# Graph attention on Trainium2: the last graph's three last tiles as f16 halves, and its closing steps in halves

### What does this kernel compute?

```python
Wh = jnp.einsum('bnf,of->bno', h, W)
ei = Wh @ a1
ej = Wh @ a2
att = ei[:, :, None] + ej[:, None, :]
att = _bn(att, g1, b1)
att = jnp.where(att >= 0, att, ALPHA * att)
att = _bn(att, g2, b2)
att = jax.nn.softmax(att, axis=2)
att = att * adj
h_prime = jnp.einsum('bij,bjo->bio', att, Wh)
h_prime = _bn(h_prime, g3, b3)        # mean and variance over graphs and nodes
return jax.nn.elu(h_prime)
```

### What was edited?

For graph 15 alone, tiles 5, 6 and 7 are multiplied as f16 halves too. The halves of their `wh` are made on the chip (`late_high` on ScalarE, `late_low` on VectorE) in a buffer of row logits that is free by then. The masked tiles get their halves by `high` and `low`, and in the last tile the three products of each half of 512 columns are put together, so that a half is finished ahead of the other. The inverses are spread by transpositions instead of multiplications with a unit matrix, and ahead of tile 6 instead of ahead of tile 7. `norm` and `squares` of graph 15 run in halves of 512 columns. The sums over graphs 0 to 14 are added up ahead of the end (`early_sums`). The squares of graph 14 move ahead of `high(15, 7)`, and the mask of tile 7 comes ahead of the inverse. The core of the diff:

```diff
...
@@ -1278,6 +1278,7 @@
     LATE_STORES = {(0, 0): 10, (0, 3): 11, (1, 3): 12, (1, 5): 13}
     FIRST_EARLY = 4
     CENTRED = KD + 1
+    LATE_SPLIT = (5, 6, 7)
...
+        sum3, square3 = sb("c_sum3", [P, KD, B], F32), sb("c_square3", [P, KD, B], F32)
+        late_wh = ahead["eb"][(B - 2) % 2][:].bitcast(F16)[:, 0:2 * len(LATE_SPLIT) * D].rearrange("p (w t d) -> p w t d", w=2, d=D)
+        late = slice(LATE_SPLIT[0], LATE_SPLIT[-1] + 1)
...
@@ -1324,15 +1327,18 @@
...
-        is_split = lambda g: g >= T and g % T in SPLIT
-        splits = lambda g: (g // T - 1) * len(SPLIT) + len([t for t in SPLIT if t < g % T])
-        split_tile = lambda s: (s // len(SPLIT) + 1) * T + SPLIT[s % len(SPLIT)]
+        splits_of = lambda b: SPLIT + LATE_SPLIT if b == B - 1 else SPLIT
+        is_split = lambda g: g >= T and g % T in splits_of(g // T)
+        splits = lambda g: (g // T - 1) * len(SPLIT) + len([t for t in splits_of(g // T) if t < g % T])
...
                     if is_split(g):
                         s = splits(g) % 2
-                        terms = [(whs[b % 2][:, t, w, own], p[:, s, half(h)], h)
+                        if t in SPLIT:
+                            part = lambda w: whs[b % 2][:, t, w, own]
+                        else:
+                            e.wait_ge(late_low_done, 1)
+                            part = lambda w: late_wh[:, w, t - LATE_SPLIT[0], own]
+                        terms = [(part(w), p[:, s, half(h)], h)
                                  for w, ps_ in ((0, (pth, ptl)), (1, (pth,))) for p in ps_ for h in range(2)]
+                        if g == TILES - 1:
+                            terms.sort(key=lambda term: term[2])
                     else:
                         terms = [(wh[b % 2][:, t, own], masked[:, g % MR, half(h)], h) for h in range(2)]
                     for n, (w, p, h) in enumerate(terms):
-                        mm = e.matmul(p_u[:, o, half(h)], w, p, start=(t == 0 and n < 2), stop=(t == T - 1 and n >= len(terms) - 2),
+                        final = n >= len(terms) - 2 if g < TILES - 1 else n % 3 == 2
+                        mm = e.matmul(p_u[:, o, half(h)], w, p, start=(t == 0 and n < 2), stop=(t == T - 1 and final),
                                       skip_group_check=True)
+                        if g == TILES - 1 and n == 2:
+                            mm.then_inc(last_half, 1)
...
                 e.wait_ge(rinv_done, 1)
                 e.wait_ge(y_done, TILES)
                 for k in range(T):
-                    mm = e.matmul(p_e[:, k * P:(k + 1) * P], rinv[:, k:k + 1].to_broadcast([P, P]), ident[:], start=True, stop=True)
+                    mm = e.transpose(p_e[:, k * P:(k + 1) * P], rinv[:, k:k + 1].to_broadcast([P, P]), ident[:])
...
@@ -1502,9 +1518,9 @@
             for i in range(4, B + LAG):
                 sums(i - 2)
                 products(i - 2, 5)
-                products(i - 2, 6)
                 if i - 2 == B - 1:
                     spread_last()
+                products(i - 2, 6)
                 products(i - 2, 7)
...
                     return
+                if b == B - 1:
+                    for h in range(2):
...
+                        e.activation(unread[:, n % 2, 0:HALF], u_of(b)[:, o, half(h)], ACT.Square, bias=minus_centre[:, o:o + 1],
+                                     accum_out=square3[:, o, b - 1 + h:b + h]).then_inc(square_done, 1)
+                    return
                 n = (b - 1) * KD + o
                 e.wait_ge(norm_done, b * KD + o + 1)
                 if n == 0:
@@ -1562,6 +1586,10 @@
                 after(e, square_done, n - 1)
...
+
+            def late_high():
+                e.wait_ge(wh_loaded[(B - 1) % 2], ((B - 1) // 2) * 16)
+                e.activation(late_wh[:, 0], wh[(B - 1) % 2][:, late, :], ACT.Copy).then_inc(late_high_done, 1)
 
...
-                squares(i - 4, 0)
+                if i != B + 2:
+                    squares(i - 4, 0)
                 relu(i - 1, 0)
                 exp(i - 2, 6)
                 place_e(i - 1)
@@ -1663,10 +1692,18 @@
                 exp(i - 1, 1)
                 relu(i - 1, 3)
                 relu(i - 1, 4)
-                squares(i - 4, 1)
+                if i != B + 2:
+                    squares(i - 4, 1)
                 exp(i - 1, 2)
                 relu(i - 1, 5)
                 high(i - 1, 1)
+                if i == B + 1:
+                    late_high()
+                    high(B - 1, 5)
+                    high(B - 1, 6)
+                    for o in range(KD):
+                        squares(B - 2, o)
+                    high(B - 1, 7)
 
         @block.vector
         def _(e):
...
 
+            def late_low():
+                e.wait_ge(late_high_done, 1)
+                e.tensor_tensor(late_wh[:, 1], wh[(B - 1) % 2][:, late, :], late_wh[:, 0], ALU.subtract).then_inc(late_low_done, 1)
+
...
                 if b == B - 1:
                     e.wait_ge(last_taken, 1)
                     e.wait_ge(square_done, (B - 3) * KD)
-                    e.wait_ge(*((u_first, B) if o == 0 else (pv_done, TILES)))
-                    e.tensor_tensor_reduce(u_of(b)[:, o, :], p_u[:, o, :], rinv_all[:], 1.0, 0.0, ALU.mult, ALU.add,
-                                           sum3[:, o, b - 1:b]).then_inc(norm_done, 1)
+                    for h in range(2):
+                        if h == 0:
+                            e.wait_ge(last_half, o + 1)
+                        else:
+                            e.wait_ge(*((u_first, B) if o == 0 else (pv_done, TILES)))
+                        e.tensor_tensor_reduce(u_of(b)[:, o, half(h)], p_u[:, o, half(h)], rinv_all[:, half(h)], 1.0, 0.0, ALU.mult,
+                                               ALU.add, sum3[:, o, b - 1 + h:b + h]).then_inc(norm_done, 1)
                     return
...
+
+            def link(ins):
+                n[0] += 1
+                ins.then_inc(fin, 1)
+                e.wait_ge(fin, n[0])
+
+            total = 1.0 / (B * N)
+            off, mean, spread, ve3, rstd3, moved, off_early, spread_early, ve3_early = (sc3[:, k, :] for k in range(9))
+            scale3, shift3, shift3_up = (keep["norm3"][:, k, :] for k in range(3))
+
+            def early_sums():
+
+                e.wait_ge(const_loaded, 16)
+                e.wait_ge(norm_done, (B - 1) * KD)
+                e.wait_ge(square_done, (B - 2) * KD)
+                link(e.tensor_reduce(off_early, sum3[:, :, 0:B - 2], AX, ALU.add))
+                link(e.tensor_scalar(off_early, off_early, total, None, ALU.mult))
+                link(e.scalar_tensor_tensor(off_early, centre, -(B - 1.0) / B, off_early, ALU.mult, ALU.add))
+                link(e.tensor_reduce(spread_early, square3[:, :, 0:B - 2], AX, ALU.add))
+                link(e.tensor_scalar(spread_early, spread_early, total, EPS, ALU.mult, ALU.add))
+                link(e.scalar_tensor_tensor(ve3_early, variance, 1.0 / B, spread_early, ALU.mult, ALU.add))
+                link(e.tensor_scalar(shift3_up, g3b3_sb[:, 1, :], 1.0, None, ALU.add))
 
...
                 logits(i, 1)
                 mask(i - 1, 6)
                 add(i - 1, 7)
+                if i == B:
+                    late_low()
+                    low(B - 1, 5)
+                    norm(i - 2, 1)
+                    mask(i - 1, 7)
+                    invert(i - 1)
+                    low(B - 1, 6)
+                    low(B - 1, 7)
+                    early_sums()
+                    continue
                 norm(i - 2, 1)
                 invert(i - 1)
                 logits(i, 2)
                 mask(i - 1, 7)
                 mask(i, 0)
-            e.wait_ge(norm_done, B * KD)
-            n = [0]
-
-            def link(ins):
-                n[0] += 1
-                ins.then_inc(fin, 1)
-                e.wait_ge(fin, n[0])
-            e.wait_ge(const_loaded, 16)
-            total = 1.0 / (B * N)
-            off, mean, spread, ve3, rstd3, moved = (sc3[:, n, :] for n in range(6))
-            scale3, shift3, shift3_up = (keep["norm3"][:, n, :] for n in range(3))
-            link(e.tensor_reduce(off, sum3[:], AX, ALU.add))
-            link(e.tensor_scalar(off, off, total, None, ALU.mult))
-            link(e.scalar_tensor_tensor(off, centre, -(B - 1.0) / B, off, ALU.mult, ALU.add))
+            e.wait_ge(norm_done, B * KD + 2)
+
+            link(e.tensor_reduce(moved, sum3[:, :, B - 2:B], AX, ALU.add))
+            link(e.scalar_tensor_tensor(off, moved, total, off_early, ALU.mult, ALU.add))
             link(e.tensor_tensor(ve3, off, off, ALU.mult))
-            link(e.scalar_tensor_tensor(ve3, variance, 1.0 / B, ve3, ALU.mult, ALU.subtract))
-            link(e.tensor_scalar(ve3, ve3, EPS, None, ALU.add))
-            link(e.tensor_tensor(mean, centre, off, ALU.add))
-            link(e.tensor_scalar(shift3_up, g3b3_sb[:, 1, :], 1.0, None, ALU.add))
-            e.wait_ge(square_done, (B - 1) * KD)
```

(37 more changed lines are left out.)

### Where does the old version spend its time?

The page is one execution under the profiler, slowest core; times in us unless marked ns, Lnnn a source line. Parts: engine busy times, 40 slices in busy tenths (PEclk is TensorE's granted clock), DMA queues, the critical chain, the costliest instruction groups (busy, mean ns, idle before and its releaser), DMA issues. The chain is left out here.

```text
span 927.6 us, 15720 instructions; the slowest of 8 cores (920.7 to 927.6 us)
## 1 busy us (share of the span) xinstructions
PE 858.4 (93%) x5996; PEld 520.0 (56%) x5996; DVE 784.8 (85%) x1149; ACT 644.7 (69%) x738; POOL 326.7 (35%) x312
## 2 busy tenths in 40 slices
PE   2898988986989999999999999999859999999998
PEld 2787977863434444444444444444425665767787
DVE  5998869989899999999999999999487755868752
ACT  2787838958868988899888889988254053544640
POOL 3777400003444434354343444434020203423420
PEclk9999997977999999999999999999959999999999
DMA  8588455615697777897878788876040001203001
GB/s 249 167 254 232 174 169 220 199 55 170 182 311 236 213 234 263 258 291 237 246 258 272 226 279 239 259 231 201 0 125 1 23 2 69 92 23 114 1 24 69
DMA packets 59051, 159.31 MB, mean 172 GB/s; under 512 B 5600, under 2 KB 28640, under 8 KB 55392
## 3 DMA queue, kind: packets, MB, share of 16 engines
q1 hardware_dynamic: 56384, 154.11, 51.7%
q0 software_dynamic: 2592, 4.20, 3.1%
HBM read 145.51 MB, written 16.97 MB: 175 GB/s over the span
## 5 line engine op out<-in xcount | busy, mean ns | idle before, releaser
L1447 PE MATMUL c_p_u<-c_masked,wh 128*128 128x512 f32 x904 | 398.6, 598 | 8.3 <-DVE c_masked L1692 5.9
L1447 PEld LDWEIGHTS c_p_u<-c_masked,wh 128*128 128x128 f32 x904 | 170.8, 191 | 215.4 <-issue 199.7
L1396 POOL TENSOR_TENSOR c_acc<-c_acc,c_prob 128x1024 f32<-128x1024 f32 x48 | 137.1, 2857 | 192.7 <-ACT c_prob L1542 137.7
L1542 ACT ACTIVATE c_prob<-c_y,exp_bias,bend_sign 128x1024 f32<-128x1024 f32 x128 | 156.6, 1232 | 22.7 <-DVE c_masked L1692 13.4
L1692 DVE TENSOR_TENSOR c_masked<-c_prob,adjr 128x1024 f32<-128x1024 f32 x128 | 163.0, 1292 | 1.4 <-DMA adjr<-in_adj_t 1.3
L1679 DVE SCALAR_TENSOR_TENSOR c_y<-c_p_e,line_scale,c_y 128x1024 f32<-128x1024 f32 x127 | 156.8, 1266 | 7.9 <-ACT c_y L1524 7.2
L1524 ACT ACTIVATE c_y<-eb,relu_bias,relu_scale 128x1024 f32<-128x1024 f32 x125 | 152.5, 1233 | 1.6
L1396 POOL TENSOR_TENSOR c_acc<-c_prob 128x1024 f32<-128x1024 f32 x16 | 43.8, 2738 | 56.0 <-ACT c_prob L1542 56.0
L2054 POOL TENSOR_TENSOR adjr<-adjr,d_kept 128x1024 f32<-128x1024 f32 x16 | 39.4, 2480 | 56.9 <-DMA adjr<-in_adj 56.9
L1396 DVE TENSOR_TENSOR c_acc<-c_acc,c_prob 128x1024 f32<-128x1024 f32 x48 | 58.4, 1217 | 0.1
L331 PE MATMUL a_turned<-ident,own_u 128*128 128x128 f32 x256 | 35.1, 284 | 7.8 <-ACT own_u L283 5.8
(11 more groups left out here) (505 smaller groups left out, 1746.9 us busy)
## 6 DMA issues: line engine op xcount, KB each, us to landing
adjr<-in_adj_t SPq DMA_DIRECT2D x128, 512.0 KB, 7.5
wh<-wh_dram SPq DMA_DIRECT2D x14, 1024.0 KB, 10.2
wh_dram<-d_adjt SPq DMA_DIRECT2D x10, 1024.0 KB, 6.4
eb<-e_dram SPq DMA_DIRECT2D x16, 512.0 KB, 6.3
adjr<-in_adj SPq DMA_DIRECT2D x16, 512.0 KB, 3.4
c_rinv_all<-z_dram SPq DMA_DIRECT2D x15, 512.0 KB, 5.6
d_zx<-in_x SPq DMA_DIRECT2D x7, 1024.0 KB, 7.8
b_tb<-tau_dram SPq DMA_DIRECT2D x9, 512.0 KB, 4.5
```

The source lines that it names most:

```text
L1396: e.tensor_tensor(acc[:, b % 2, :], first, prob[:, g % PR, :], ALU.add).then_inc(acc_done, 1)
L1447: mm = e.matmul(p_u[:, o, half(h)], w, p, start=(t == 0 and n < 2), stop=(t == T - 1 and n >= len(terms) - 2), skip_group_check=True)
L1542: e.activation(prob[:, g % PR, :], y[:, g % YR, :], ACT.Exp, bias=shift[:, t, b:b + 1], scale=sg[:, t:t + 1]).then_inc(exp_done, 1)
```

### How long did it take before?

| what | value |
|---|---|
| median of 3 runs | 929.38 us (928.03 to 929.76) |
| the profiled execution's own time | 929.62 us |
| its span, slowest core (all cores 920.7 to 927.6) | 927.6 us |
| TensorE busy | 858.4 us, 93% |
| VectorE busy | 784.8 us, 85% |
| ScalarE busy | 644.7 us, 69% |
| GpSimd busy | 326.7 us, 35% |
| granted TensorE clock, 658 to 669 us | 1.00 |
| granted TensorE clock, 672 to 680 us | 0.51 |
| f32 products into `c_p_u` | 904 records, 398.6 us |
| f16 products with `c_pth` into `c_p_u` | 120 records, 33.3 us |

### What was expected?

The prediction took TensorE to set the end of the last graph: split tiles save 2.6 us and spreading 0.8 us, so products end 3.4 us earlier; the close saves 1.2 us, together 4.6 us, giving 924.9 us (923.2 to 927.3 us).

### Faster or slower?

Change in run time: -0.44%.

The changed kernel took 926.09 us (median of 20 runs) against 930.54 us for the kernel before (median of 20 runs). The ratio is 0.9956, 95% interval 0.9936 to 0.9975: about 4.1 us faster (2.3 to 6.0 us). The medians count every run, and the ratio leaves out the runs in which the cores of a die showed a lower granted clock and took longer. The profiled execution took 925.48 us against 929.62 us, with core spans of 916.9 to 923.6 us.

What follows compares the result with a forecast made beforehand.

Steps and rivals of the forecast that it cites:

- three terms: Savings forecast in the last graph: split tiles 2.6 us, spreading 0.8 us, close 1.2 us, together 4.6 us.
- TensorE sets the end of the last graph, and nothing behind it holds the gain back: Last graph: TensorE never idles during the products, later work waits for it, so a gain comes through in full.
- Three split tiles save 2.6 us: Last graph's products: a split tile takes 2.59 us against 3.47 us in f32, three save 2.6 us.
- Transpositions save 0.8 us: Spreading on TensorE: about 1.0 us (an estimate) instead of 1.79 us, 0.8 us less.
- The close is 1.2 us shorter: Behind the last products: half-size norm and square, two links behind the square, about 2.2 us to the power, 1.2 us less.
- The halves come in time: VectorE has low halves of tiles 5 and 7 at about 655.6 and 661.5, TensorE needs them at 656.5 and 662.8.
- The way to a loss: Late halves idle TensorE, clock falls from 1.00 to 0.51, about 932.5 us; chance of slower by over 0.2%: 0.04.

### Why was the prediction right?

The prediction took 4.6 us off about 929.5 us and forecast 924.9 us. The changed kernel took 926.09 us, 1.2 us more, and in the same 20 runs the kernel before took 930.54 us, 1.0 us more than the forecast started from. The ratio measured 0.9956 (0.9936 to 0.9975), about 4.1 us, and in the traces the start of layer 1 came 19.82 - 15.21 = 4.61 us earlier after the start of the last sums, on every core. The main cause is TensorE's shorter path through the last graph: its products end 3.54 us earlier (14.04 to 10.50 us), 2.6 us of that by the f16 halves of tiles 5 to 7 and 0.9 us by the transpositions. The other 1.1 us are the shorter close behind the products.

The path was as forecast, and each of its three terms came within 0.15 us of its size. That their sum fits to a hundredth is luck in part: the products gained 0.14 us more than the 3.4 us forecast, and the close 0.12 us less than the 1.2 us forecast.

- **TensorE sets the end of the last graph, and nothing behind it holds the gain back.** True. It had no gap in this stretch in either kernel, and from layer 1's start to the end the cores took 252.45 us on average before and 252.36 us after.
- **Three split tiles save 2.6 us.** True. With the halves alone, spreading and close left as before, the products ended 2.62 us and GpSimd's power started 2.61 us earlier, and the kernel took 0.9971 of its time (0.9955 to 0.9987). With the halves undone and the rest of the change kept, the power came 2.31 us later, not 2.6: the f16 products end so close together that the squares queue on ScalarE, which is worth 0.2 us of the difference; the other 0.1 us lies between the products' end and the last norm's start, 0.15 us with the halves and 0.04 us without. In both kernels VectorE goes from the third norm to the last without idle time; why the distance differs was not tested. The Trainium skill, FP8 and Floating Point Precision, TensorE Precision Notes, says that true FP32 takes four passes through the array. The trace agrees: 24 f32 records for three tiles took 10.30 us before (644.54 to 654.84), 3.43 us a tile, against 2.59 us for a tile in three f16 products, a ratio of 1.33, close to four to three. (Tiles 5 and 6, two of the three that the change shortens, took 3.47 us each, 656.54 to 663.49.)
- **Transpositions save 0.8 us.** A little more: 0.87 us instead of 1.79 us. With multiplications put back at the new place the products ended 0.92 us and the power started 0.91 us later. The Trainium skill, TensorE: Matmul & The Clock Gate, Terms, calls the transpose mode four times faster for FP32. The trace shows about twice for these eight 128x128 spreads, 1.79 to 0.87 us, and the measurement decides.
- **The close is 1.2 us shorter.** This term was mis-sized by a tenth: it measured 1.08 us, when the old close was put back (power at 14.08 us instead of 13.00). The prediction took 0.6 us for a half square and no queue. With the read of its sum, a record of 0.18 us behind each, the squares start 0.71 us apart, four of them in a row, so the last starts at 667.64 though its norm was done at 667.38. From the last norm's start to the power it is 2.35 us, where 2.2 us were forecast. Of the 1.08 us, the halves bring 0.78 us (with whole norms and squares the power started at 13.78 us instead of 13.00) and the early sums 0.30 us.
- **What it did not price.** Where the transpositions stand has a worth of its own, 0.37 us, with norms in halves: ahead of tile 7 instead of tile 6 they let the products end at the same time, but the first norm waits for ScalarE's copy of the inverses, and the power starts at 13.37 us instead of 13.00. With norms and squares whole the place was worth nothing to be seen: the transpositions and the place together brought 0.92 us there, and the transpositions by themselves 0.91 us.
- **The halves come in time.** True: the low half of tile 7 ended at 662.90, 0.9 us before the tile (1.3 us were forecast). Whether they need the earlier mask and squares for it was not tested. The way to a loss, an idle TensorE at half its clock, did not come about; its granted clock was 1.00 from 656 to 667 us.

Put in one after the other, the parts move the start of the power from 17.61 to 15.00 us (the f16 halves, 2.61), to 14.08 us (the transpositions and their place, 0.92) and to 13.00 us (the new close, 1.08), together the 4.61 us measured. The close needs the new place of the transpositions for 0.37 us of its share.

### What carries over to other kernels?

At the end of a stage that all later work waits for, look for the engine without gaps and shorten its last work, even if other engines get more to do: here four casts and four subtractions, for which TensorE never waited, bought 2.6 us. Behind it, work in halves pays only as far as the slowest engine of the relay keeps pace, so price each engine's spacing (here 0.71 us a square against 0.65 us a half of products) and give the first half its operands earlier. For a change of half a per cent, measure from a common event inside the trace, and check that the stretches ahead of it and behind the change stay as they were. Such a distance repeats to hundredths of a microsecond where whole runs differ by microseconds: the products ended at 10.50 to 10.51 us in the changed kernel and in each of the three variants that kept halves and transpositions.

### What did the runs show that was not expected?

- The stretch from the last sums to layer 1 was the same on all cores of a run to 0.02 us, while the sums started anywhere from 649.09 to 655.22 us before and 649.31 to 656.04 us after. Most of the difference between cores is made earlier than the change; what makes it was not tried.
- With norms in halves, the order of two pieces of TensorE work, the spreading and one tile, moved the end of the block by 0.37 us without moving TensorE's own end by more than 0.01 us.
